# Gated queries sent with the normed rows through scatter, tiles and gather, with a mask made of 32 by 32 tiles

## What was changed

The gated query is written beside the normed row (y is twice as wide), so the scatter sends 512 values for each row, the zeroing of xs_d covers twice the width, and the scatter waits for the query. For each tile of 128 rows the normed half goes to SBUF and the query half is copied from DRAM to DRAM, into four more blocks of the rows of kd_d. The gather brings 1024 values instead of 768, the query is transposed with the key (four transposes for a gathered tile instead of two), and the product with W is gone, with the addition on GpSimd that made W and the eviction of the product. In self-attention the mask is laid by 16 matmuls of 32 by 32 by 224, four for each bank, in place of four of 112 by 112 by 224. The costs, ranks and biases of the planner are given anew, so the order on all engines is another.

```diff
 NQ = NE * NV
 KDW = (11, 18)
+KPH = [(t > KDW[0]) + (t > KDW[1]) for t in range(NT)]
 WC = 2 * 768
 C_ID, C_LE, C_LC, C_GT, C_LT, C_BD2, C_SL, C_IO, C_IE, C_RM, C_L5 = (
...
-Z_UNITS = [UNITS[3 + i] for i in range(NB)]
+Z_UNITS = [UNITS[3 + i] for i in range(2 * NB)]
 L_UNITS = [UNITS[12 + 2 * i] for i in range(1 + NE)]
 F_UNITS = [UNITS[22 + i] for i in range(2 * NE)]
 
 COST = {
-    "T": {"pb": (0.1, 0.26), "idx": (0.48, 0.68), "sta": (0.19, 0.28), 
-        "G": (0.43, 0.6), "R": (0.87, 1.03), "Sc": (0.74, 0.9), "Ss": (0.98, 1.15), "at": (0.49, 0.65),
+    "T": {"pb": (0.1, 0.26), "idx": (0.17, 0.24), "sta": (0.19, 0.28), 
+        "G": (0.43, 0.6), "R": (0.87, 1.03), "Sc": (0.74, 0.9), "Ss": (0.8, 0.97), "at": (0.49, 0.65),
         "cb": (0.86, 1.03), "cnt": (0.2, 0.36), "combine0": (0.54, 0.7), "combine1": (0.99, 1.06),
...
@@ -308,9 +305,9 @@
         add("V", ("top", b), 0.6, r, [("T", ("logits", b))])
         add("A", ("q", b), 0.75, 0, [("V", ("top", b)), ("V", ("q2m", b - 1))])
         add("A", ("qe", b), 0.85, 0, [("A", ("q", b))])
-        add("V", ("q1", b), 0.43, r + 600, [("A", ("qe", b))])
+        add("V", ("q1", b), 0.43, r, [("A", ("qe", b))])
         add("A", ("qx", b), 0.42, 0, [("V", ("q1", b))])
-        add("V", ("q2m", b), 0.43, r + 600, [("A", ("qx", b))])
+        add("V", ("q2m", b), 0.43, r, [("A", ("qx", b))])
 
     def route(self, p, r):
         add, last = self.add, PAIRS[p][-1]
@@ -319,8 +316,8 @@
         add("V", ("cum", p), 0.34, r, [("T", ("cnt", p))])
         add("V", ("pick", p), 0.7, r, [("V", ("cum", p))])
         for b in PAIRS[p]:
-            add("P", ("scatter", b), 1.05, r, [("V", ("pick", p)), ("V", ("y", b))]
-                + [("S", ("zero", i)) for i in range(NB)])
+            add("P", ("scatter", b), 1.05, r, [("V", ("pick", p)), ("V", ("q2m", b))]
+                + [("S", ("zero", i)) for i in range(2 * NB)])
 
     def tables(self, g, r):
         add, last = self.add, [p for p in range(NP) if PAIRS[p][-1] == GROUPS[g][-1]][0]
@@ -365,15 +362,12 @@
     def batch(self, b, r):
         add, g = self.add, GOF[b]
         free = [("V", ("oproj", 1, NB - 1))]
-        add("P", ("W", b), 2.4, r, [("T", ("qTx", b - RQ)), ("T", ("inf", b - RQ)), ("V", ("tb", g, N_TB - 1))] + free)
+        add("P", ("W", b), 2.4, r, [("T", ("inf", b - RQ)), ("V", ("tb", g, N_TB - 1))] + free)
         add("T", ("inf", b), 1.3, r, [("P", ("W", b)), ("V", ("split", 0))], ("V", ("msk", 2, b)))
         for i in range(4):
             add("V", ("msk", i, b), 1.0, r, [("T", ("inf", b)), ("V", ("msk", i - 1, b) if i else ("msk", 3, b - 1))]
                 + ([("T", ("cb", b - RM))] if i else []))
-        add("T", ("qTx", b), 0.8, r + 20, [("P", ("W", b)), ("P", ("qTf", b - RQ)), ("T", ("okx", 2 * (b - RQ) + 1)),
-                                            ("V", ("q2m", b))], ("A", ("qTx", b)))
-        add("A", ("qTx", b), 0.55, r, [("T", ("qTx", b))])
-        add("P", ("qTf", b), 0.67, r, [("A", ("qTx", b)), ("V", ("msk", 2, b)), ("T", ("okx", 2 * (b - 2) + 1))])
+        add("P", ("qTf", b), 0.67, r, [("A", ("kTx", 2 * b + 1)), ("V", ("msk", 2, b)), ("T", ("okx", 2 * (b - 2) + 1))])
 
     def scan(self, n, r):
         add = self.add
@@ -383,13 +377,13 @@
         kv = ("P", ("gk", n))
         add("P", ("gk", n), 1.0, r - 60, [("S", ("kd", KDW[b] if b < len(KDW) else NT - 1)), ("V", ("msk", 0, b)), ("T", ("ovx", n - RK)),
                                           ("T", ("stx", (n - RK) // 2)), ("A", ("es", n - RK))] + free)
-        add("T", ("kTx", n), 0.2, r - 20, [kv, ("T", ("at", n - 2))], ("A", ("kTx", n)))
+        add("T", ("kTx", n), 0.2, r - 20, [kv, ("T", ("at", n - 2))] + ([("P", ("qTf", b - 1))] if j else []), ("A", ("kTx", n)))
         add("A", ("kTx", n), 0.36, r - 20, [("T", ("kTx", n))])
         add("T", ("G", n), 0.43, r - 20, [kv, ("V", ("msk", 1, b)), ("V", ("si", n - 2)), ("P", ("qg", n - 2))], ("A", ("dec", n)))
         add("A", ("es", n), 0.42, r - 20, [kv, ("V", ("si", n - 4)), ("V", ("drn", (n - 4) // 2))])
         add("A", ("dec", n), 0.76, r - 20, [("T", ("G", n))])
         add("V", ("si", n), 0.47, r - 20, [("A", ("dec", n)), ("A", ("es", n)), ("T", ("okx", n - 2)), ("T", ("siT", n - 2))])
-        add("T", ("at", n), 0.45, r - 10, [("A", ("kTx", n)), ("A", ("qTx", b)), ("T", ("okx", n - 2))], [("V", ("am", n))] * 2)
+        add("T", ("at", n), 0.45, r - 10, [("A", ("kTx", n)), ("T", ("okx", n - 2))], [("V", ("am", n))] * 2)
         add("V", ("am", n), 0.63, r - 10, [("T", ("at", n)), ("V", ("msk", 1, b))])
         state = [("V", ("hz", b)), ("P", ("qTf", b))] if j else []
         add("T", ("okx", n), 1.2 if j else 0.8, r, [("V", ("am", n)), ("V", ("si", n)), ("P", ("qg", n - 2))] + state,
...
-        cst = sbuf(root, "cst", [128, C_BD])
+        cst = sbuf(root, "cst", [128, C_CB])
         xbo = sbuf(root, "xbo", [S, NB, D])
-        y = sbuf(root, "y", [S, RY, D])
-        yq = sbuf(root, "yq", [S, NB, D])
+        y = sbuf(root, "y", [S, RY, 2 * D])
         wm = sbuf(root, "wm", [128, NE * WC])
         wqm = sbuf(root, "wqm", [128, 2, NE + 256])
         wom = sbuf(root, "wom", [128, 2, 256])
@@ -585,8 +578,8 @@
         sg = sbuf(root, "sg", [128, 2, 256])
         ident = cst[:, C_ID:C_ID + 128]
         x2 = xbo
-        xs_d = nc.dram_tensor("xs_d", [NE * CAP, D], f32)
-        kd_d = nc.dram_tensor("kd_d", [128 * NT, 768], f32)
+        xs_d = nc.dram_tensor("xs_d", [NE * CAP, 2 * D], f32)
+        kd_d = nc.dram_tensor("kd_d", [128 * NT, 1024], f32)
 
         att = ExitStack()
         wqk = sbuf(att, "wqk", [128, 2, 2, 256])
@@ -623,7 +616,6 @@
         def G(name, shape, dt=f32):
             return sbuf(root, name, shape, dt)
 
-        W = G("W", [S, RQ, 2 * S])
         Wb = G("Wb", [S, RQ, 2, 2 * S], bf16)
         inf = G("inf", [S, NB, 8])
         sg1 = G("sg1", [128, NB])
@@ -634,11 +626,10 @@
         wc = G("wc", [S, RM, 2, S])
         frow = G("frow", [128, RM, S])
         flb = G("flb", [S, NB])
-        kv = G("kv", [S, RK, 768])
-        qTs = G("qTs", [128, RQ, 2, 2 * S])
+        kv = G("kv", [S, RK, 1024])
         qTf = G("qTf", [128, 2, 2, S])
         es = G("es", [S, 4, 256])
-        kTx = G("kTx", [128, 2, 2, S])
+        kTx = G("kTx", [128, 2, 4, S])
         ed = G("ed", [S, 2, 256])
         dc = G("dc", [S, 2, 256])
         si = G("si", [S, 2, 256])
...
-            e.dma_start(cst[:, C_CB:C_CB + 112], consts[:, C_CB:C_CB + 112]).then_inc(l_cm, 16)
+            e.dma_start(wm[:, 0:C_BD - C_CB], consts[:, C_CB:C_BD]).then_inc(l_cm, 16)
             e.dma_start(wv[:, :, :], watt[:, 2, :, :]).then_inc(l_wv, 16)
             e.dma_start(rw_sb[:, 0:2, :].rearrange("p a n -> p (a n)"), rows[0:512].partition_broadcast(S)
                         ).then_inc(l_rows, 16)
@@ -787,22 +779,24 @@
@@ -787,22 +779,24 @@
                     e.wait_ge(t_S, turn[Z_UNITS[t]] + 1)
                     if t == 0:
                         e.wait_ge(p_set, n_set)
-                    e.dma_start(xs_d[896 * t:896 * t + 896, :].rearrange("(a p) d -> p a d", p=128),
+                    c = D * (t // NB)
+                    e.dma_start(xs_d[896 * (t % NB):896 * (t % NB) + 896, c:c + D].rearrange("(a p) d -> p a d", p=128),
                                 xs[:, 0, :].unsqueeze(1).to_broadcast([128, 7, D])).then_inc(l_zero, 16)
                 elif what == "later":
                     e.wait_ge(t_S, turn[L_UNITS[t]] + 1)
                     if t == 0:
+                        e.wait_ge(v_cst, 3)
                         e.dma_start(wom[:, :, :], wo_moe).then_inc(l_wm[0], 16)
                     else:
                         e.dma_start(wm[:, (t - 1) * WC:t * WC], wmoe[t - 1]).then_inc(l_wm[(t - 1) // 4], 16)
                 elif what == "kd":
                     e.wait_ge(v_kk, t + 1)
                     e.wait_ge(v_ls, 2 * t + 2)
-                    e.dma_start(kd_d[128 * t:128 * t + 128, :], kd[:, t % RD, :]).then_inc(d_kd[t % RD], 16)
+                    e.dma_start(kd_d[128 * t:128 * t + 128, 0:768], kd[:, t % RD, :]).then_inc(d_kd[t % RD], 16)
                 elif what == "gx":
                     g = TG[t]
                     if t == 0:
-                        e.wait_ge(l_zero, 16 * NB)
+                        e.wait_ge(l_zero, 32 * NB)
                     if t == GT0[g]:
                         e.wait_ge(v_li, 6 * g + 6)
                         for i in range(RY):
@@ -811,12 +805,15 @@
                         e.wait_ge(t_xT, t - RX + 1)
                     e.load(first, eti[0:1, 0, t:t + 1])
                     row = e.snap(first, min_val=0, max_val=NE * CAP - 128)
-                    e.dma_start(xs[:, t % RX, :], xs_d[bass.ds(row, 128), :]).then_inc(d_xs[t % RX], 16)
+                    e.dma_start(xs[:, t % RX, :], xs_d[bass.ds(row, 128), 0:D]).then_inc(d_xs[t % RX], 16)
```

(103 more changed lines are left out.)

## The computation

```python
x = x + attn(layernorm(x), Wq, bq, Wk, bk, Wv, bv, Wo, bo)
x = x + xattn(layernorm(x), ctx, ctx, mask, Wq, Wk, Wv, Wo, bo)
x = x + ffn(layernorm(x), ...)

# ffn, cut: x rows go to their two experts, in order, and come back weighted
x = rms_norm(h, norm_w)
rw, sel = top_k(softmax(x @ Wg.T), 2)
q = swish(x_of_expert @ Wq.T)             # Wq is the same for every expert
k = swish(x_of_expert @ Wk[e].T)
v = x_of_expert @ Wv[e].T
g = log_sigmoid(x_of_expert @ Wf[e].T) / 8
o = gsa_chunk(q, k, v, 1 - exp(g), g)      # scan with states hk, hv
out = rms_norm((o_of_row * rw).sum(experts), gnorm_w) @ Wo.T
```

## Baseline

| | before |
|---|---|
| time, median of 3 runs | 408.86 us (408.33 to 410.3) |
| profiled execution, its own time | 408.64 us |
| its span | 406.8 us |
| granted TensorE clock, mean | 0.992 |
| TensorE matmul busy | 386.0 us (95%) |
| VectorE, ScalarE, GpSimd busy | 301.5, 287.6, 134.9 us |
| chain that ended last, share of TensorE | 71% |
| TensorE busy, 40 to 100 us | 59.38 of 60 us |
| TensorE busy, 200 to 240 us | 36.92 of 40 us |
| TensorE busy, 300 to 350 us (scan) | 49.71 of 50 us |
| mean DMA share, 0 to 20, 20 to 40, 40 to 60 us | 0.87, 0.80, 0.65 |

### Its profile

The page is one execution under the profiler, slowest core; times in us unless marked ns, Lnnn a source line. Parts: engine busy times, 40 slices in busy tenths (PEclk is TensorE's granted clock), DMA queues, the critical chain, the costliest instruction groups (busy, mean ns, idle before and its releaser), DMA issues.

```text
span 406.8 us, 11331 instructions
## 1 busy us (share of the span) xinstructions
PE 386.0 (95%) x3867; PEld 292.2 (72%) x3867; DVE 301.5 (74%) x985; ACT 287.6 (71%) x782; POOL 134.9 (33%) x193
## 2 busy tenths in 40 slices
PE   7899999999999999999997989998999999999994
PEld 5786787777677777777675547565768888888883
DVE  3877887779797778787774897985557876987662
ACT  4134848879669698999996487677885676667551
POOL 4503142033226444443022860532032244334220
PEclk9999999999999999999999899999999999999998
DMA  6969844443246330232002135537233122212101
GB/s 194 190 189 327 277 164 105 121 124 132 92 123 214 116 90 6 45 91 76 2 15 74 44 143 169 195 128 229 101 113 123 60 79 57 87 42 67 51 13 45
DMA packets 23207, 45.88 MB, mean 113 GB/s; under 512 B 2792, under 2 KB 14792, under 8 KB 23152
## 3 DMA queue, kind: packets, MB, share of 16 engines
q1 hardware_dynamic: 20704, 36.59, 29.3%
q0 software_dynamic: 2048, 7.34, 6.5%
q10 hardware_dynamic: 400, 1.22, 0.9%
HBM read 26.80 MB, written 18.35 MB: 111 GB/s over the span
## 4 chain that ended last, share of the span: by engine, by line
PE 71%; DVE 11%; ACT 6%; issue 5%; DMA 4%; POOL 2%; DVEq 0%; ACTq 0%; POOLq 0%
PE ps L830 53%; PE ps L833 18%; DVE sc L1254 3%; DMA kv<-kd_d,idk 2%; DMA kd_d<-kd 1%; ACT sc L1586 1%; POOL xs_d L1790 1%; DVE nms L1261 1%; DVE qkT L1209 1%; DMA xbo<-in_x 1%; ACT pT L1594 1%; ACT u L1651 1%; ACT u L1649 1%; DVE kd L1443 1%; DVE sq L1308 1%
## 5 line engine op out<-in xcount | busy, mean ns | idle before, releaser
L1586 ACT ACTIVATE sc<-sc,nm 112x375 f32<-112x375 f32 x128 | 76.2, 614 | 3.9 <-DVE nm L1254 3.7
L1254 DVE CUSTOM_DVE_ANT_0 sc<-ps,mkb 112x375 f32<-112x375 f32 x128 | 64.9, 543 | 18.6 <-PE ps L830 18.4
L830 PE MATMUL ps<-wm,xsT 128*128 x168 | 61.1, 500 | 2.5 <-DVE eti L1366 1.5
L833 PEld LDWEIGHTS ps<-cst,sc 112*125 112x125 f32 x384 | 47.5, 188 | 10.5 <-issue 5.0
L833 PE MATMUL ps<-cst,sc 112*125 112x112 f32 x384 | 54.9, 280 | 0.0
L1594 ACT ACTIVATE pT<-ps 125x448 f32<-125x448 f32 x96 | 50.6, 553 | 2.9 <-PE ps L833 2.5
L830 PEld LDWEIGHTS ps<-wm,xsT 128*128 128x128 f32 x168 | 30.7, 193 | 22.8 <-issue 21.1
L1580 ACT ACTIVATE pT<-ps 112x448 f32<-112x448 f32 x32 | 16.7, 544 | 22.4 <-PE ps L833 22.0
L830 PE MATMUL ps<-cxT,cqT 32*112 32x375 f32 x256 | 28.5, 517 | 1.8 <-DVE nm L1254 1.3
L1261 DVE TENSOR_REDUCE nms<-ps 112x2 f32<-112x224 f32 x64 | 22.3, 383 | 9.9 <-PE ps L830 9.8
L1692 ACT ACTIVATE okb<-okb,sm 112x64 f32<-112x64 f32 x64 | 21.4, 336 | 9.1 <-DVE sm L1489 8.9
(11 more groups left out here) (234 smaller groups left out, 936.3 us busy)
## 6 DMA issues: line engine op xcount, KB each, us to landing
kd_d<-kd SPq DMA_DIRECT2D x21, 384.0 KB, 2.5
xs_d<-xs SPq DMA_DIRECT2D x8, 896.0 KB, 5.4
wm<-in_wmoe SPq DMA_DIRECT2D x8, 768.0 KB, 4.3
cxp<-in_ctx SPq DMA_DIRECT2D x8, 420.4 KB
cxT<-in_ctxT SPq DMA_DIRECT2D x32, 93.8 KB, 3.4
xs<-xs_d SPq DMA_DIRECT2D x21, 128.0 KB, 2.1
mki<-in_mask SPq DMA_DIRECT2D x8, 164.1 KB, 4.2
out<-xbo SPq DMA_DIRECT2D x8, 112.0 KB, 1.9
```

The lines of the kernel that those rows point to most:

```text
L830: return e.matmul(o, l, r, start=start, stop=stop)
L833: return e.transpose(o, i, ident[0:n, 0:n])
L1254: e.tensor_tensor_reduce(sc[:, m % RS, j, :], ps[0:S, bk, 0:NK], mkb[:, b % 2, :], 1.0, 3e38, ALU.add, ALU.min, nm[:, m % RS, j:j + 1]).th ...
L1586: e.activation(sc[:, n % RS, j, :], sc[:, n % RS, j, :], ACT.Exp, bias=nm[:, n % RS, j:j + 1], scale=-1.0).then_inc(a_ex, 1)
```

## Measured

Slower: a run takes 4.8% more time than it did.

The changed kernel took 429.99 us (median of 10 runs, 424.81 to 432.94) against 409.1 us for the kernel before: ratio 1.0483, 95% interval 1.0441 to 1.0524. It is slower by 20.9 us by the medians (19.8 us by the ratio, which is taken from fast runs alone), where 405.1 us was forecast.

The account below looks back on a forecast made before the run. TensorE was taken to bound the kernel where the change acts: 5.6 (products) - 3.2 (transposes) + 2.4 (masks) = 4.8 us, less 1 us for scatter, lists and gathers, leaves 3.8 us saved: 405.1 us, range 400.8 to 409.2.

Parts of the forecast that it names:

- TensorE bounds the kernel: Where the change acts: TensorE busy 49.71 of 50 us in the scan and nearly all of the attention stretch.
- the transposes: Gathered tiles: two more transposes in each of 16, at 0.2 us for the second pair, 3.2 us come back.
- Seven of the eight products with the one-hot matrix: One-hot query products: three behind the 1.53 us idle and four in the scan count, 7 x 0.8 = 5.6 us off.
- the additions gone from GpSimd: Additions removed from GpSimd (POOL), with eight evictions gone from ACT: said to lie off the path.
- the longer scatter, the copies and the wider rows: Scatter waiting for its gated query, gathered rows a third larger and waiting for a DRAM copy: 1 us taken off the gain.
- The wait on the router's lists: Where the last tile lists are made: TensorE's 1.53 us idle may grow, as DVE bounds the list work.
- The small masks: Self-attention: 32 by 32 mask matmuls remove one change of tile shape, 0.15 us in each of 16 units, 2.4 us.
- The strongest way to the other side: Ahead of the scan: serial scatter, copies and gathers expose 6 us against 2 us saved, 413 us; slower overall 0.13.
- masks bound by their issue: Self-attention, part of the 413 us case: the small mask matmuls are limited by their issue and save nothing.

## Afterwards

### Why the prediction of 405.1 us was wrong

**The main cause.** The change made the kernel slower by 20.9 us (429.99 against 409.1 us). About half of that, 10 to 11 us, has nothing to do with queries or masks: in the new order of GpSimd, blocks of three and six folds (multiplications of an expert's weights by the weights of the norm, 0.9 us each) directly follow the statistics that VectorE's write of the normed rows waits for. That write, 0.41 us by itself, took 2.51 and 4.58 us behind the blocks; TensorE idled 1.80 and 3.03 us for it, and then ran on at a lower granted clock: 0.67 in one stretch of 5 us behind the shorter stall, 0.56 and 0.75 in two behind the longer one. Idle time and lost clock make 9.9 us. With nothing changed but two folds told to wait until the rows were written, the write took 0.41 us, the granted clock in those stretches was 1.00, and the changed kernel took 418.97 us instead of 429.99 us (11.0 us less; 10.1 us by the ratios to the kernel before, each with its own runs of it). The Trainium skill says in SBUF — State Buffer, section "Who interferes with whom", that VectorE and GpSimd share a pair of SBUF ports as an exclusive lock, and that a VectorE instruction in a 2-port mode, which a `tensor_scalar` can enter, blocks fully behind a GpSimd instruction that was issued first. With that rule the trace agrees, and goes further: the write stood behind six instructions in a row, not one, and ended 0.14 us after the last. In which mode the write ran, and so whether the lock is the reason, no run here shows.

**The second cause.** The traffic of the queries cost 8.1 us where it was measured: put into the kernel before, with its order and its work kept, eight more writes of zeros, 21 copies of 128 KB from DRAM to DRAM and gathers of 1024 instead of 768 values raised it from 410.09 to 418.14 us. The zeros and the copies were 3.6 us of it, the wide gathers 4.4 us. The copies share a queue with the stores of keys and values, and VectorE's idle time ahead of its key write rose from 9.5 us to 14.2 us, all ended by such a store; whether the queue or the shared DMA engines hold the store back isn't shown. That the traffic costs as much in the changed kernel is argued: the two causes come from different kernels, and their sum, 18 to 19 of the 20.9 us, leaves out the savings, which have to be paid for as well.

**Point by point.**

- TensorE bounds the kernel, so its sum of work is the change of the time: the first half held, the second failed. The product of 7.5 us busy went and the transposes rose by 3.8 us (3.2 us forecast). But the sum counted only TensorE's own work and took the feeding of TensorE as given. Its idle time rose from 20.8 to 33.0 us.
- Seven of the eight products with the one-hot matrix count, at 0.8 us each, 5.6 us: the rows that this went by show 1.02, 0.87 and 0.97 us a product, and not 0.75 to 0.95 us; seven would be 6.5 us. That is 0.9 us in favour of the change, and doesn't bear on the miss.
- The new order of the engines was put at nothing, without a reason; the additions gone from GpSimd were called off the path. This is the step that cost most, 10 to 11 us. GpSimd was less busy (129.3 against 134.9 us) and cost more: what counts is what stands beside it on VectorE.
- 1 us was taken off for the longer scatter, the copies and the wider rows: this is the term that was mis-sized. Without the longer scatter the traffic already measured 8.1 us. The trace before showed that the gathers landed in 3.9 us, and that VectorE idled 9.5 us ahead of the key writes; I took this as slack. The wait on the router's lists, named as one that may grow, went from 1.5 to 2.4 us.
- The small masks save 0.15 us for each of 16 units, 2.4 us: measured alone, the masks made the kernel faster by 0.8 us (408.8 against 409.61 us; by the ratio 1.6 us, interval 0.5 to 2.7 us). The constants are four times as large and the cast of the mask waited 3.2 us for them, which put the first unit off by 2.9 us; at the last unit 0.9 us of this was left.
- The strongest way to the other side was 413 us, by traffic ahead of the scan with nothing for TensorE to fill it: the direction was right, and the traffic alone came to 418 us. Its price was too low, and it had the loss ahead of the scan, where with the wide gathers part of it fell into the scan (TensorE's idle time from 320 to 360 us went from 0.3 to 1.4 us with them). The other part of it, masks bound by their issue that save nothing, isn't what was measured. The folds weren't in it.
- What stays open: the changed kernel with the two waits stands 9.4 us above the kernel before (418.97 against 409.61 us), and the traffic alone gives 8.1 us. The product less the transposes should give 2 to 4 us back and the masks some 1 us, so an estimated 4 to 7 us more are lost. The traces say where: at the first matmul on a tile the kernel with the two waits is 6.2 us behind (230.1 against 223.9 us), the kernel with the traffic 1.6 us (225.5 us). TensorE idles 7.6 us instead of 4.8 us in the first 40 us, and 5.9 us instead of 3.1 us from 200 to 240 us, at a clock of 0.91 instead of 0.96. Which of the new order, the query in front of the scatter, the wider scatter and the late mask constants does it wasn't tried apart.

### What to carry to other kernels

When an order is planned anew, look at which GpSimd work stands right behind the instruction that releases VectorE: here a block of elementwise GpSimd work held up a VectorE write until the whole block was done, and TensorE paid with idle time and then, about as much again, with its clock. A wait that put the block behind the write gave 10 to 11 us. A data path moved from a product on TensorE to DMA isn't free because the queues look half empty: price it at the stores that are issued behind it, and at the landing that each step of a scan waits for.

### What was not expected of the hardware

- This VectorE write (112x256 values, SBUF to SBUF), started while GpSimd ran folds back to back, wasn't let in between two of them: 4.58 us behind six folds, 2.51 us behind three, 1.75 us behind two in the kernel before, 0.41 us alone. VectorE's instructions on scores in PSUM kept their 0.55 us beside the same six folds.
- The profile counts the whole wait of such a write as VectorE's busy time (5.00 of 5 us): it looks busy, and not blocked.
- A stall of 3.03 us on TensorE was followed by a stretch of 5 us at a granted clock of 0.56, and one of 5 us at 0.75: 5 x 0.44 + 5 x 0.25 = 3.5 us of full clock, about as much as the wait.
- Gathers of 112 rows of 4 KB landed in 4.6 us (median), of 3 KB in 3.9 us.
